# Self-attention operands in two fp32r parts instead of three bf16 parts, with the heads as the outer loop

### What does this kernel compute?

```python
def _L0_attn_ref(w, Wq, Wk, Wv, Wr, u_bias, v_bias):   # w: (4, 1024, 256), 16 heads of 16
    r = _sin_rpe(Lq, D, w.dtype)                         # (2 * 1024 - 1, 256)
    q = (w @ Wq.T).reshape(B, Lq, H, d_head).transpose(0, 2, 1, 3)
    k = (w @ Wk.T).reshape(B, Lq, H, d_head).transpose(0, 2, 1, 3)
    v = (w @ Wv.T).reshape(B, Lq, H, d_head).transpose(0, 2, 1, 3)
    rp = (r @ Wr.T).reshape(2 * Lq - 1, H, d_head).transpose(1, 0, 2)
    AC = jnp.einsum('bhid,bhjd->bhij', q + u_bias[None, :, None, :], k)     # content
    BD = jnp.einsum('bhid,hjd->bhij', q + v_bias[None, :, None, :], rp)     # positions
    BD = _rel_shift(BD)
    attn = jax.nn.softmax((AC + BD) * scale, axis=-1)
    out = jnp.einsum('bhij,bhjd->bhid', attn, v)
    return out.transpose(0, 2, 1, 3).reshape(B, Lq, D)
...
x = x + _L0_attn_ref(_layernorm(x, axis=-1), L0_attn_Wq, L0_attn_Wk, L0_attn_Wv, L0_attn_Wr, L0_attn_u_bias, L0_attn_v_bias)
```

### What does the change do?

The operands are kept as two fp32r parts (a high part, and the rest) with three products of parts, so that an operand has 48 rows; those of the content scores lie on partitions 64 to 111, those of the position scores on 0 to 47. A part is made in two steps, by ScalarE and by VectorE, straight from PSUM. The scale of -0.25 goes into the weights. The loops of the first stage are unrolled. The heads are the outer loop and the four batches the inner one, unrolled within it, so the loop's body holds 32 tiles. The position operand of one head is loaded once for four batches (two buffers), no longer of all heads ahead of the loop. `ub` has four buffers, `qv`, `qu` and `kk` two. Increments of a semaphore of their own (`s_taken`, `s_sp`) stand behind waits.

```diff
-TERMS = [(0, 0), (0, 1), (0, 2), (1, 0), (1, 1), (1, 2), (2, 0), (2, 1)]
+TERMS = [(0, 0), (0, 1), (1, 0)]
...
-        xhat = basis[:, 0, :].rearrange("p (a t e) -> p a t e", a=PAIR, t=BT)
-        xT = basis[:, 1, :].rearrange("p (a c n) -> p a c n", a=PAIR, c=KC)
+        xhat = sb("xhat", [P, 2, BT, D], fp32)
+        xT = sb("xT", [P, 2, KC, BLK], fp32)
...
-        full = sb("full", [P, FSLOTS, BLK], fp32)
-        rest = sb("rest", [P, FSLOTS, BLK], fp32)
-        parts = sb("parts", [P, SLOTS, 3, BLK], bf16)
+        parts = sb("parts", [P, SLOTS, 2, BLK], fp32r)
...
-                def third(count, slot, fslot):
-                    pool.wait_ge(s_mid, count)
-                    nc.gpsimd.tensor_tensor(parts[:, slot, 2, :], rest[:, fslot, :], parts[:, slot, 1, :],
-                                            ALU.subtract).then_inc(s_lo, 1)
-                for c in range(RU):
-                    third(c + 1, *ways(c))
-
-                def group(g, positions):
-                    for u in range(GC):
-                        third(g * GC + RU + u + 1, *ways(RU + u))
-                        if positions is not None and u % 3 == 2:
-
-                            n = positions * (GC // 3) + u // 3
-                            pool.dma_start(t.rp[n * DH:(n + 1) * DH, :, :],
-                                           d["rsplit"][TERMS[n][1], :, :].rearrange("(h e) n -> e h n", e=DH)
-                                           ).then_inc(t.s_rp, 16)
...
+                def project(k, u):
+                    pe.wait_ge(s_lo, RU + (k - 1) * CPB + READ[u] if k > 0 else RU)
                     w, oc = u // KC, u % KC
                     for c in range(KC):
                         last = nc.tensor.matmul(pU[:, u, :], wT[:, w, c, oc * P:(oc + 1) * P],
-                                                xT[:, par, c, :], start=c == 0, stop=c == KC - 1)
+                                                xT[:, k % 2, c, :], start=c == 0, stop=c == KC - 1)
                     last.then_inc(s_unit, 1)
...
+                transposes(0)
+                for k in range(NBLK):
+                    pe.wait_ge(s_xT, k + 1)
+                    for u in range(UPB):
+                        project(k, u)
+                    if k + 1 < NBLK:
+                        transposes(k + 1)
+                    for pair in range(2):
+                        values(k, pair)
...
+                def high(k, j):
+                    bank, operand, chunk = CUTS[j]
+                    n = RU + k * CPB + j
+                    slot_free(n)
+                    act.wait_ge(s_unit, RU + k * UPB + bank + 1)
+                    if operand == KK:
+                        nc.scalar.activation(parts[:, n % SLOTS, 0, :], pU[:, bank, :], ACT.Copy).then_inc(s_hi, 1)
                     else:
...
+                        nc.scalar.activation(parts[:, n % SLOTS, 0, :], pU[:, bank, :], ACT.Identity,
+                                             bias=uvs[:, operand, chunk:chunk + 1]).then_inc(s_hi, 1)
+
+                turned(0)
+                for k in range(NBLK):
+                    for j in range(CPB):
+                        high(k, j)
+                    if k + 1 < NBLK:
+                        turned(k + 1)
...
-                def cut(g, c):
-
-                    slot, fslot = ways(c)
-                    count = g * GC + c + 1
-                    dve.wait_ge(s_full, count)
-                    nc.vector.tensor_copy(parts[:, slot, 0, :], full[:, fslot, :]).then_inc(s_hi, 1)
-                    dve.wait_ge(s_hi, count)
-                    if type(g) is not int or count > FSLOTS:
-                        dve.wait_ge(s_lo, count - FSLOTS)
-                    nc.vector.tensor_tensor(rest[:, fslot, :], full[:, fslot, :], parts[:, slot, 0, :],
-                                            ALU.subtract).then_inc(s_rest, 1)
...
+                nc.vector.tensor_scalar(wT[:, 0, :, :], wT[:, 0, :, :], -0.25, None, ALU.mult).then_inc(s_scaled, 1)
...
+                def low(k, j):
+                    bank, operand, chunk = CUTS[j]
+                    n = RU + k * CPB + j
+                    both = j if operand == KK or operand == QV else j + 1
+                    dve.wait_ge(s_hi, RU + k * CPB + both + 1)
+                    high_part = parts[:, n % SLOTS, 0, :].bitcast(fp32)
+                    if operand == KK:
+                        nc.vector.tensor_tensor(parts[:, n % SLOTS, 1, :], pU[:, bank, :], high_part,
+                                                ALU.subtract).then_inc(s_lo, 1)
+                    else:
+                        nc.vector.scalar_tensor_tensor(parts[:, n % SLOTS, 1, :], pU[:, bank, :],
+                                                       uvs[:, operand, chunk:chunk + 1], high_part,
+                                                       ALU.add, ALU.subtract).then_inc(s_lo, 1)
...
+                normalised(0)
+                normalised(1)
+                for k in range(NBLK):
+                    for j in range(CPB):
+                        low(k, j)
+                    for pair in range(2):
+                        keep_values(k, pair)
+                    if k + 2 < NBLK:
+                        normalised(k + 2)
...
         QW = L + 2
-        qv = sb("qv", [P, 4, QW], bf16)
-        qu = sb("qu", [P, 4, L], bf16)
-        kk = sb("kk", [P, 4, L], bf16)
-        ub = sb("ub", [P, 2, UW], fp32)
+        NS = len(TERMS)
+        KR = NS * DH
+        HALF = P // 2
+        qv = sb("qv", [KR, 2, QW], fp32r)
+        rp = sb("rp", [KR, 2, RW], fp32r)
+        qu = sb("qu", [HALF + KR, 2, L], fp32r)
+        kk = sb("kk", [HALF + KR, 2, L], fp32r)
+        ub = sb("ub", [P, 4, UW], fp32)
         bd = sb("bd", [P, 4, L], fp32)
         sc = sb("sc", [P, 4, L], fp32)
         pt = sb("pt", [P, 2, L], fp32)
...
         def steps(eng, step):
 
-            step(0, True, False, False)
-            step(1, True, True, False)
-            with eng.Fori(2, NH) as m:
-                step(m, True, True, True)
-            step(NH, False, True, True)
+            for b in range(B):
+                step((0, b), True, b >= 1, b >= 2)
+            with eng.Fori(1, H) as h:
+                for b in range(B):
+                    step((h, b), True, True, True)
+            step((H, 0), False, True, True)
+
+        def later(n, it, count):
+
+            return type(n) is not int or n * TPB + it >= count
...
-                def load(dst, operand, two, side, s):
-
-                    b, h = two // (H // 2), two % (H // 2)
+                def load_positions(h, half):
                     for g, term in enumerate(TERMS):
-                        pool.dma_start(dst[g * DH:(g + 1) * DH, bass.ds(two % 2 * 2, 2), 0:L],
-                                       d["qsplit"][operand, term[side], bass.ds(h * 2 * DH, 2 * DH),
-                                                   bass.ds(b * L, L)].rearrange("(a e) n -> e a n", e=DH)).then_inc(s, 16)
-                load(qv, QV, 0, 0, s_qv)
-                load(kk, KK, 0, 1, s_kq)
-                load(qu, QU, 0, 0, s_kq)
-                with pool.Fori(0, NH // 2 - 1) as two:
-                    pool.wait_ge(s_u, two * 2 * TPB + 1)
-                    load(qv, QV, two + 1, 0, s_qv)
-                    pool.wait_ge(s_ac, two * 2 * TPB + 1)
-                    load(kk, KK, two + 1, 1, s_kq)
-                    load(qu, QU, two + 1, 0, s_kq)
+                        pool.dma_start(rp[g * DH:(g + 1) * DH, half, :].bitcast(fp32),
+                                       d["rsplit"][term[1], bass.ds(h * DH, DH), :]).then_inc(s_rp, 16)
+
+                def load(dst, row, operand, side, head, s):
+                    h, b = head
+                    for g, term in enumerate(TERMS):
+                        pool.dma_start(dst[row + g * DH:row + (g + 1) * DH, b % 2, 0:L].bitcast(fp32),
+                                       d["qsplit"][operand, term[side], bass.ds(h * DH, DH), b * L:(b + 1) * L]).then_inc(s, 16)
+
+                load_positions(0, 0)
+                load(qv, 0, QV, 0, (0, 0), s_qv)
+                load(kk, HALF, KK, 1, (0, 0), s_kq)
+                load(qu, HALF, QU, 0, (0, 0), s_kq)
+
+                def step(h, b, last):
+                    m = h * B + b
+                    if not (last and b == B - 1):
+                        head = (h, b + 1) if b + 1 < B else (h + 1, 0)
+                        pool.wait_ge(s_u, m * TPB + 1)
+                        if b == 0 and not last:
+                            load_positions(h + 1, bass.ds((h + 1) % 2, 1) if type(h) is not int else (h + 1) % 2)
+                        load(qv, 0, QV, 0, head, s_qv)
+                        pool.wait_ge(s_ac, m * TPB + 1)
+                        load(kk, HALF, KK, 1, head, s_kq)
+                        load(qu, HALF, QU, 0, head, s_kq)
+                with pool.Fori(0, H - 1) as h:
+                    for b in range(B):
+                        step(h, b, False)
```

(213 more changed lines are left out.)

126 lines of the change are left out of this document (28 added, 98 removed).

### What does the profiler show before the change?

How to read it: one execution, slowest core, us unless ns; L and a number is a source line. 1 busy time by engine, 2 the same in 40 slices (tenths; PEclk the granted TensorE clock), 3 DMA queues, 4 the chain that set the end, 5 groups by cost and what they waited for, 6 DMA issues and landing times. The chain is left out here.

```text
span 2709.7 us, 68709 instructions
## 1 busy us (share of the span) xinstructions
PE 2161.8 (80%) x20724; PEld 1680.0 (62%) x20980; DVE 2024.9 (75%) x4150; ACT 1544.7 (57%) x1851; POOL 667.8 (25%) x1028
## 2 busy tenths in 40 slices
PE   5474788888878888888888888888867899797994
PEld 3242666666656666666666666666645677697993
DVE  6473788888877888888888888878887777654564
ACT  3244666666666666666666666666623566443551
POOL 3344212221222212121212121212010100247034
PEclk8786999999999999999999999999978999878997
DMA  5968999999999999999999999999920300115454
GB/s 183 172 175 279 351 354 352 355 353 362 351 349 346 350 354 354 363 360 356 353 364 352 362 355 360 350 353 352 352 73 35 123 1 0 48 57 166 128 168 134
DMA packets 247602, 718.33 MB, mean 265 GB/s; under 512 B 36859, under 2 KB 95727, under 8 KB 247279
## 3 DMA queue, kind: packets, MB, share of 16 engines
q1 hardware_dynamic: 214639, 641.91, 65.7%
q0 software_dynamic: 32896, 75.56, 11.1%
HBM read 360.29 MB, written 357.04 MB: 265 GB/s over the span
## 5 line engine op out<-in xcount | busy, mean ns | idle before, releaser
L615 ACT ACTIVATE ub<-pu 128x1152 f32<-128x1152 f32 x512 | 578.9, 1131 | 508.4 <-DMA ring<-ub 455.9
L639 DVE CUSTOM_DVE_ANT_0 sc<-pa,bd 128x1024 f32<-128x1024 f32 x512 | 626.6, 1224 | 294.6 <-PE pa L532 267.5
L630 DVE COPY pt<-pp 128x512 f32<-128x512 f32 x1024 | 659.2, 683 | 25.2 <-PE pp L543 21.1
L602 ACT ACTIVATE sc<-sc,mn 128x1024 f32<-128x1024 f32 x512 | 586.3, 1145 | 129.8 <-DVE mn L639 125.5
L543 PE MATMUL pp<-ident_sb,sc 128*128 128x128 f32 x4096 | 579.4, 286 | 17.6 <-issue 17.1
L543 PEld LDWEIGHTS pp<-ident_sb,sc 128*128 128x128 f32 x4096 | 454.6, 145 | 126.4 <-issue 125.0
L523 PE MATMUL pu<-rp,qv 128*128 (+2 forms) x1920 | 361.8, 308 | 144.1 <-ACT ub L615 122.6
L559 PE MATMUL po<-pt,vh 128*32 128x128 f32 x8192 | 335.5, 282 | 153.5 <-DVE on L658 117.6
L523 PEld LDWEIGHTS pu<-rp,qv 128*128 (+1 forms) x1920 | 177.7, 101 | 243.1 <-issue 174.5
L559 PEld LDWEIGHTS po<-pt,vh 128*32 128x32 f32 x8192 | 197.1, 110 | 184.8 <-issue 122.8
L466 POOL DMA_DIRECT2D kk<-qsplit x256 | 129.1, 505 | 710.8 <-PE pa L532 681.4
(11 more groups left out here) (208 smaller groups left out, 2888.3 us busy)
## 6 DMA issues: line engine op xcount, KB each, us to landing
ring<-ub SPq DMA_DIRECT2D x512, 576.0 KB, 5.2
bd<-ring SPq DMA_DIRECT2D x512, 512.0 KB, 6.2
qsplit<-parts SPq DMA_DIRECT2D x48, 384.0 KB, 3.9
qv<-qsplit POOLq DMA_DIRECT2D x256, 64.0 KB, 5.5
kk<-qsplit POOLq DMA_DIRECT2D x256, 64.0 KB, 5.8
qu<-qsplit POOLq DMA_DIRECT2D x256, 64.0 KB, 6.6
xsort<-zeros SPq DMA_DIRECT2D x16, 624.0 KB, 6.8
sorted_x<-xsort SPq DMA_DIRECT2D x78, 128.0 KB, 2.7
```

Source lines behind the costliest of these rows:

```text
L602: nc.scalar.activation(sc[:, it % 4, :], sc[:, it % 4, :], ACT.Exp, scale=-1.0, bias=mn[:, it % 4:it % 4 + 1]).then_inc(s_exp, 1)
L615: nc.scalar.activation(ub[:, it % 2, :].rearrange("p (c n) -> p c n", c=3), pu[:, :, 0:UB], ACT.Copy).then_inc(s_ub, 1)
L630: nc.vector.tensor_copy(pt[:, it % 2, c * 512:(c + 1) * 512], pp[:, c, :]).then_inc(s_pt, 1)
L639: nc.vector.tensor_tensor_reduce(out=sc[:, it % 4, :], in0=pa[:, :], in1=bd[:, it % 4, :], scale=1.0, scalar=3e38, op0=ALU.add, op1=ALU.mi ...
```

### How fast was the old version?

| | before |
|---|---|
| median of 3 runs | 2713.04 us (2709.67 to 2713.83) |
| profiled execution, its own time | 2711.36 us |
| span of the profile | 2709.7 us |
| TensorE busy | 2161.8 us, 80% |
| VectorE busy | 2024.9 us, 75% |
| ScalarE busy | 1544.7 us, 57% |
| GpSimd busy | 667.8 us, 25% |
| mean granted TensorE clock | 0.929 |
| DMA | 718.33 MB, mean 265 GB/s |

### Did it help?

The edit cost 2.4% of the run time.

The kernel after takes 2777.04 us (median of 4 runs, 2770.74 to 2786.97) against 2711.89 us (median of 4) for the kernel before: a ratio of 1.0244, 95% interval 1.0212 to 1.0276, so 65 us slower.

The account below looks back on a forecast made before the run. The prediction took full DMA engines to bound the loop. 45 us ahead of the loop and 45 us in it made 90 us off 2713; with 12 us taken back it expected 2635 us, range 2575 to 2715.

Parts of the forecast that it names:

- the longer loop body and the added semaphore steps: Attention loop: these two costs together take back 12 us of the 90 us gain.
- Ahead of the loop, 45 us less: Stage before the loop: two-step split and 2 KB rows bring 220 us to some 165 to 180, 45 us less.
- In the loop, 45 us less by cheaper loads: Attention loop: fewer operand bytes in longer rows save between 17 us (bytes alone) and 78 us; 45 us taken.
- The premise, that the DMA engines bound the old loop: Loop of the kernel before: DMA engines are busy all the time at 353 GB/s, at 3.40 us a tile.
- the 2.8 hoped for: Loop's operand loads: longer rows might cost the other queue's 2.8 us a MB, not 4.0; then 78 us in all.
- Four ub buffers bring little: Loop's ring writes: ScalarE's wait follows from full DMA engines, so four buffers for two bring little by themselves.
- TensorE as the strongest way to the other side: Loop: dearer TensorE work passes 3.5 us a tile, losing 50 us or more, 2725 us; slower given 0.10.

### Why was the prediction wrong?

The prediction was 2635 us: 90 us of gain, less 12 us that were taken back, without a working, for the longer loop body and the added semaphore steps. The measured time is 2777 us.

**The main cause is the length of the loop's body.** The change unrolls four batches in it, 32 tiles for 8. At 14 jumps back TensorE stands still for 5.4 to 8.1 us, 94 us in all, while instructions are fetched anew (111 us idle in front of the transposes for 18 before; 3.41 MB on the first instruction queue for 0.62). It then runs at half clock, 1.2 GHz, for a while, some 7 us in the stop looked at. Cutting the body of the changed kernel to 16 tiles, with head and batch taken from a register and all else kept, took 2659.9 us, 117 us less. Lengthening the body of the old kernel to 32 tiles, with all else kept, took 2835.6 us, 121 us more, with 14 stops of 83 us in all. Two edits in opposite directions give nearly the same price. The rest of it goes with a lower clock (in the loop 0.87 with 32 tiles, 0.91 with 16), but no run separates the two. The 16-tile run also has short waits of its own, some 29 us more than the changed kernel has, so that 117 us is if anything too low.

Why 32 tiles are fetched again and 16 are not can be read off the counts. A tile has 31.75 matmul records in the page of the profile (4096, 1920, 1024, 8192 and 1024 over 512 tiles) and as many weight loads, 63.5 in all: 2032 for 32 tiles before any wait or semaphore step, 1016 for 16. The Trainium skill, "Runtime: NRT & Kernel Launch", section "Instruction fetch mechanics", gives TensorE room for 2048 instructions and says that a taken branch whose target is not in the current two-page window must fetch the target's page before it can go on. By that room 32 tiles with their waits are over and 16 are well under, which is an estimate from the page's figure. The traces agree: with 32 tiles a packet of 16.4 KB comes about every 11 us throughout the loop, 170 more than before in all, and with 16 tiles there is none between 236 and 1928 us. They do not bear out a window of two pages, by which 16 tiles would have been fetched again too. No run here looked for the edge between 16 and 32. The second instruction queue grew as well (0.99 MB for 0.24), and VectorE pauses at its jump in the stop looked at; no run separates its part.

**The added semaphore steps cost 53 us.** The prediction gave 12 us to them and the body together. With the 16-tile body, leaving out seven of TensorE's steps a tile, and the four or five at the start of a pair, took the time from 2659.9 to 2606.4 us (2584 to 2620), an average of some 14 ns a step. They are instructions on the engine that is busy 87% of that loop: its shortest tile at full clock takes 2.82 us with them and 2.61 us without. That these two terms, 117 and 53 us, were put at 12 is the step that failed.

**Without these two the sum of the prediction was near.** The changed kernel with 16 tiles and few steps is 107 us faster than before; 90 us were forecast. That they come so near is in part luck, for the terms were off in both directions. By its trace the loop begins at 141.7 us and lasts 1709 us.

- *Ahead of the loop, 45 us less.* It was 79 us; the stage was put at 165 to 180 us and took 141. The forecast took its busy DMA engines (0.91 at 164 GB/s) for the whole stage, but that row is of 60 to 120 us alone, and the 60 us before it have 0.56. Between 60 and 220 us TensorE in the kernel before waits 51.9 us for ScalarE's copies into `basis`; in the changed kernel the like wait comes to 1.2 us after the first 20 us, and between 60 and 120 us TensorE is busy all the time while 288 GB/s are moved. No run separates the shorter split, the longer rows and the unrolled loops.
- *In the loop, 45 us less by cheaper loads.* With both losses removed it is 32 us (1709 for 1741), and that with the four ub buffers. The premise, that the DMA engines bound the old loop, held: leaving out the loads of two operands, 5.4% of the bytes, shortened that loop by 5.9%. But the longer rows did not become cheap: the software queue of the changed kernel takes 8.6% of 2777 us for 60.87 MB, 3.9 us a MB, against 4.0 before and the 2.8 hoped for.
- *Four ub buffers bring little.* They bring 36 us in the changed kernel (2695.8 us with two, 2659.9 with four). That was wrong for the changed kernel, and it hid part of what the new operands cost. The kernel before was not run with four.
- *TensorE as the strongest way to the other side.* It was put at 2725 us through narrow pieces, heavier weight loads and semaphore steps. The steps were real. The heavier weight loads are there (209 ns for 100), but position and content scores together take no longer than before at full clock (0.77 us for 0.92, in the tiles shown further down), because they run side by side.

**What stays open.** With 16 tiles and few steps TensorE is busy 361 of 400 us for 324, at a clock of 0.91 for 0.99, so the new loop is close to TensorE's limit as well as to that of the DMA engines (0.99). Why the half-clock stretches come more often with the new operands than before was not tried.

### What carries over to other kernels?

Before a loop's body is unrolled further, count one repetition's instructions on its busiest engine, weight loads included, and look at the instruction queue's bytes: where they rose with the repetitions here, each jump back cost a standstill of 4 to 8 us, and on TensorE a slow clock behind it. Price instructions that only count a semaphore like any other work on the engine that sets the pace. An expected gain is best split by stage, since here 79 us really won at the start stood beside 141 us lost in the loop and hid more than half of them.

### What did the runs show of the hardware?

- A jump back in a body of 32 tiles costs 4.3 to 8.1 us (14 in the changed kernel with 94 us together, 14 in the old kernel so lengthened with 83), although the bytes fetched are few (about 186 KB in a repetition of some 119 us, on the first instruction queue). In the stop looked at, the clock falls to 1.2 GHz inside the gap.
- Matmuls on different halves of the rows overlap. The program issues all position scores (partitions 0 to 47) and then the content scores (64 to 111), but the timeline of the changed kernel with 16 tiles and few steps has the first of the content scores start 0.01 us after the first of the positions:

```profile
1357.13 0.44 PE L496 MATMUL pu<-rp,qv 48*128 x1
1357.14 0.50 PE L501 MATMUL pa<-kk,qu 48*128 48x512 f32 x1
1357.41 0.28 PE L496 MATMUL pu<-rp,qv 48*128 x1
1357.48 0.39 PE L501 MATMUL pa<-kk,qu 48*128 48x512 f32 x1
1357.53 0.44 PE L496 MATMUL pu<-rp,qv 48*128 x2
1357.90 0.40 PE L559 MATMUL po<-sel,pb 128*128 128x17 f32 x2
```

Their 2176 columns take 0.77 us from the first start to the start of what follows. In the kernel before, where both sets of scores use all 128 rows, as many columns take 0.92 us at full clock:

```profile
1301.78 0.65 PE L523 MATMUL pu<-rp,qv 128*128 x3
...
1302.48 0.38 PE L532 MATMUL pa<-kk,qu 128*128 x1
...
1302.70 0.29 PE L565 MATMUL po<-sel,pb 128*128 128x17 f32 x2
```

The Trainium skill, "TensorEngine Tiling (Array Packing)", section "Key Properties", says that different tiles can load weights and multiply in parallel; the trace agrees for the matmuls.

- In the kernel before, a DMA busy share of 1.00 did mean full: at 353 GB/s, 5.4% fewer bytes gave 5.9% less time in the loop.
